# Gate blocks of a feed-forward layer evaluated in two runs of four, and three more row sums on ScalarE

## The edit

`JOBS` of steps 7 to 14 is laid out anew: the eight gate blocks stand in steps 7 and 11, four in each, where before two stood in each of steps 7, 9, 11 and 13. The up blocks, `q1`, `k1` and `v1` move with them. In steps 9, 11 and 13 of `ACT_SUMS` a 1 stands for a 0: ScalarE makes the row sums of four of the step's eight heads, which VectorE made before. The rest of the kernel is the same text; banks and waits follow from the order in `JOBS`.

```diff
-ACT_SUMS = (2, 2, 2, 2, 1, 1, 1, 0, 1, 0, 1, 0, 1, 0, 1, 2)
+ACT_SUMS = (2, 2, 2, 2, 1, 1, 1, 0, 1, 1, 1, 0, 1, 1, 1, 2)
...
     [("ln3T", 0), ("ln3T", 1), ("down", 3)],
-    [("wo1", 1), ("gate", 0), ("gate", 1)],
+    [("wo1", 1), ("gate", 0), ("gate", 1), ("gate", 2), ("gate", 3)],
     [("up", 0), ("up", 1), ("ln1T", 0), ("ln1T", 1)],
-    [("wo1", 2), ("gate", 2), ("gate", 3), ("q1", 0)],
-    [("up", 2), ("up", 3), ("q1", 1)],
-    [("wo1", 3), ("gate", 4), ("gate", 5)],
+    [("wo1", 2), ("up", 2), ("up", 3)],
+    [("q1", 0), ("q1", 1)],
+    [("wo1", 3), ("gate", 4), ("gate", 5), ("gate", 6), ("gate", 7)],
     [("up", 4), ("up", 5), ("k1", 0)],
-    [("k1", 1), ("gate", 6), ("gate", 7)],
-    [("up", 6), ("up", 7), ("v1", 0), ("wo2", 0)],
+    [("k1", 1), ("up", 6)],
+    [("up", 7), ("v1", 0), ("wo2", 0)],
     [("v1", 1), ("wo2", 1), ("down", 0)],
 ]
```

## What the kernel has to compute

```python
h1 = _ln(x, ln1_g, ln1_b)
x = _attn(h1, h1, a1_wq, a1_wk, a1_wv, a1_wo, a1_bo, d_q1, d_k1, d_v1, d_w1) + x
h2 = _ln(x, ln2_g, ln2_b)
x = _attn(h2, context, a2_wq, a2_wk, a2_wv, a2_wo, a2_bo, d_q2, d_k2, d_v2, d_w2) + x
h3 = _ln(x, ln3_g, ln3_b)
hg = h3 @ ff_w1 + ff_b1
a, g = jnp.split(hg, 2, axis=-1)
x = a * jax.nn.gelu(g, approximate=False) @ ff_w2 + ff_b2 + x
...
# inside _attn:
sim = jnp.einsum('bhid,bhjd->bhij', _fq(q, dq, 128.0, 8), _fq(k, dk, 128.0, 8)) * SCALE
attn = jax.nn.softmax(sim, axis=-1)
out = jnp.einsum('bhij,bhjd->bhid', _fq(attn, dw, 0.0, 8), _fq(v, dv, 128.0, 8))
```

## The kernel as it stood

| | us |
|---|---|
| median of 3 executions | 3125.11 (3123.76 to 3129.17) |
| profiled execution, its own time | 3117.04 |
| its span in the profile | 3115.2 |
| TensorE (PE) busy | 2649.0 (85%) |
| ScalarE (ACT) busy | 2327.2 (75%) |
| GpSimd (POOL) busy | 2238.5 (72%) |
| VectorE (DVE) busy | 2129.8 (68%) |

### Profiler output for the unedited kernel

How to read it: one execution, slowest core, us unless ns; L and a number is a source line. 1 busy time by engine, 2 the same in 40 slices (tenths; PEclk the granted TensorE clock), 3 DMA queues, 4 the chain that set the end, 5 groups by cost and what they waited for, 6 DMA issues and landing times.

```text
span 3115.2 us, 65505 instructions
## 1 busy us (share of the span) xinstructions
PE 2649.0 (85%) x16476; PEld 1973.3 (63%) x16476; DVE 2129.8 (68%) x4384; ACT 2327.2 (75%) x7930; POOL 2238.5 (72%) x4582
## 2 busy tenths in 40 slices
PE   2567888888888898888898888888888888988888
PEld 2345666666666666666666666666666666666666
DVE  3477777767777767777766777776777777667762
ACT  0467777878777778787787877787888777787772
POOL 0478787778777777877777877877787777777752
PEclk9778999999999999999999999999999999999999
DMA  2233333333333333333333333333333333333321
GB/s 86 48 69 68 66 68 68 68 68 75 68 65 68 75 64 72 72 65 67 72 68 68 75 68 66 69 78 67 66 77 66 68 68 72 62 77 66 70 42 28
DMA packets 617875, 209.88 MB, mean 67 GB/s; under 512 B 548304, under 2 KB 617296, under 8 KB 617296
## 3 DMA queue, kind: packets, MB, share of 16 engines
q1 hardware_dynamic: 617552, 207.06, 31.4%
HBM read 55.99 MB, written 16.78 MB: 23 GB/s over the span
## 4 chain that ended last, share of the span: by engine, by line
PE 32%; ACT 29%; POOL 14%; issue 12%; DVE 7%; DMA 4%; DVEq 0%; SPq 0%; POOLq 0%; ACTq 0%
ACT ex L597 16%; PE L L452 14%; POOL pn L952 12%; PE L L473 10%; ACT L597 5%; DMA pt<-pn 3%; PE S L533 3%; ACT gelu L625 2%; PE L L444 2%; PE O L549 2%; POOL rstd L966 1%; ACT h L632 1%; ACT xin L632 1%; DVE bn L875 1%; DVE negmax L747 1%
## 5 line engine op out<-in xcount | busy, mean ns | idle before, releaser
L952 POOL TENSOR_SCALAR pn<-ex,inv_total,inv_delta 128x128 uint8<-128x128 f32 x4096 | 1849.4, 470 | 677.3 <-DVE inv_total L779 665.7
L597 ACT ACTIVATE ex<-S,shift 128x128 f32<-128x128 f32 x4096 | 1286.4, 391 | 324.3 <-POOL pn L952 312.5
L747 DVE TENSOR_REDUCE negmax<-S 128x8 f32<-128x1024 f32 x512 | 617.5, 1206 | 135.1 <-PE S L533 126.3
L597 ACT ACTIVATION_READ_ACCUMULATOR ex<-S,shift 128x1 f32 x2176 | 510.1, 234 | 0.0
L473 PE MATMUL L<-w,y 128*128 128x256 f32 x2048 | 499.2, 400 | 3.4 <-DVE xb L849 1.7
L473 PEld LDWEIGHTS L<-w,y 128*128 128x128 f32 x2048 | 407.2, 203 | 64.5 <-DVE xb L849 3.1
L452 PE MATMUL L<-hf_hi,w_hi 128*128 128x512 f32 x1024 | 436.4, 426 | 2.0 <-DVE y L844 1.7
L452 PE MATMUL L<-hf_lo,w_hi 128*128 128x512 f32 x1024 | 404.7, 395 | 0.0
L452 PE MATMUL L<-hf_hi,w_lo 128*128 128x512 f32 x1024 | 404.6, 395 | 0.0
L533 PE MATMUL S<-km,qb 32*128 32x256 bf16 x2048 | 206.1, 278 | 222.2 <-ACT ex L597 217.3
L771 DVE TENSOR_REDUCE total<-ex 128x4 f32<-128x512 f32 (+1 forms) x352 | 307.1, 872 | 97.8 <-ACT ex L597 97.8
(11 more groups left out here) (98 smaller groups left out, 4427.1 us busy)
## 6 DMA issues: line engine op xcount, KB each, us to landing
xin<-in_x SPq DMA_DIRECT2D x32, 512.0 KB, 3.7
xr<-in_x SPq DMA_DIRECT2D x32, 512.0 KB, 3.8
xin<-in_ctx SPq DMA_DIRECT2D x32, 512.0 KB, 3.8
out<-xb SPq DMA_DIRECT2D x64, 256.0 KB, 2.2
pt<-pn SPq DMA_TRANSPOSE x512, 3.1
ex<-in_ff_w SPq DMA_DIRECT2D x2, 1024.0 KB
w<-in_ff_w SPq DMA_DIRECT2D x1, 1024.0 KB, 7.5
ex<-in_a_wq SPq DMA_DIRECT2D x2, 256.0 KB
```

The costliest lines, as they stand in the source:

```text
L597: last = act.activation(ex[:, r, h * P:(h + 1) * P], S[:, 2 * r + q, (h % 4) * P:(h % 4 + 1) * P], ACT.Exp, bias=shift[:, r, h:h + 1], sca ...
L747: dve.tensor_reduce(negmax[:, r, :], heads(S[:, 2 * r:2 * r + 2, :].rearrange("p a n -> p (a n)")), AX.X, ALU.max, negate=True).then_inc(m ...
L952: last = pool.tensor_scalar(low[:, h, :, 0], ex[:, r, h * P:(h + 1) * P], inv_total[:, r, h:h + 1], inv_delta[:, 4 * att + 3:4 * att + 4], ...
```

## Forecast, written ahead of the run

ScalarE and TensorE were taken to bound steps 7 to 14 in turn. Loads -159, sums +36, gate-block waits +50 and v1's move -48 gave -121 us: 3004 us, 8 times in 10 between 2945 and 3075.

## On the chip

New time over old: 0.975, so faster.

The changed kernel takes 3047.84 us (median of 4 executions, 3045.05 to 3049.39) against 3125.06 us: 77 us faster, a ratio of 0.975 with a 95% interval of 0.9733 to 0.9767. The forecast was 3004 us, range 2945 to 3075.

The account below looks back on a forecast made before the run.

Parts of the forecast that it names:

- 124 x 1.283 = 159 us, on the path: ScalarE, steps 7 to 14: halving the Gelu runs removes about 124 table loads of 1.283 us, 159 us, lying on the path.
- The sums cost 36 us: ScalarE's added row sums: four more cost a step 0.38 us, over 3 x 32 steps about 36 us.
- no bound: VectorE: relieved by as much as the sums cost ScalarE or more, but said not to bound the kernel.
- 50 us of waits for gate blocks: ScalarE in runs of four Gelus: 0.8 us idle per run awaiting the last gate block, 2 x 32 runs, about 50 us.
- v1 ahead of the waiting scores gains 48 us: v1's first half, ahead of scores awaiting step 14's exponentials: earlier eviction shrinks ScalarE's 6.35 us wait by 1.5 us, 48 us.
- the way to the slower side: Steps 8 and 12: Gelu runs delay exponentials, 3.5 us per run against 2.57 saved; +60 us, 3185 us; slower 0.09.
- everything but the loads: The terms besides the loads: sums +36, gate-block waits +50, v1's move -48 us.

## Looking back

### Why the prediction was right, and where its sum was not

The main cause of the 77 us is the one forecast: ScalarE loads its table 125 times instead of 249, 1.283 us each. Shown from both sides: with half of the Gelus replaced by identities of the same shape and with them half the loads taken out, order and sums as before, the old kernel fell from 3124.7 to 3009.9 us, by 115; with 128 loads and 64 tiny exponentials put back into the new schedule, the new kernel rose from 3047.8 to 3198.8 us, by 151. The path that the prediction named is borne out too: it said that TensorE stands idle 1.61 us before a set of scores because step 14's exponentials came late behind a load, and with half the loads in the old order these exponentials come 3.12 us sooner and the stand is gone. A part of the 115 us goes by way of TensorE's clock: an estimate from the mean granted clock of the profiled executions (0.957 over 3115.2 us before, 0.968 over 3008.4 us with half the loads) is 134 - 96 = 38 us at most; of the 151 us it is in the same way 60 at most (0.943 over 3190.3 us with the loads put back, 0.960 over 3047.6 us without).

The forecast, point by point:

- "124 x 1.283 = 159 us, on the path": right in kind, somewhat high. The loads were worth 115 us in the old schedule; in the new one, 177 us of added ScalarE work (13 of them the tiny exponentials) cost 151. The rest is hidden behind waits: where loads go, ScalarE waits longer for gate blocks (25 to 75 us in the old schedule with half the loads, 17 to 87 in the new one without the added loads).
- The Trainium skill, page "ScalarE: Activation LUTs", section "What ACT_TABLE_LOAD costs", gives 1283 ns for a load; the trace agrees, with a mean of 1283 ns. The same page of the Trainium skill adds about 1380 ns of drain, 2.66 us for a switch; by that, 124 switches would be an estimated 330 us. The trace shows no such gap (1.1 us of idle ahead of 63 loads in all), and the 115 and 151 us measured lie far below it.
- "The sums cost 36 us": wrong in count and in sign. The diff changes two steps, not three, and with the old sums put back the new kernel is 20 us slower, not faster. The step that failed was to price the sums on ScalarE alone and call VectorE "no bound". VectorE's sums of four heads in place of eight let normalisation start about 0.5 us sooner, and the exponentials two steps on, which wait for it, start 0.5 us sooner too. Behind step 9 that is given back by step 13; behind step 13 it lasts (step 15's exponentials at 44.85 instead of 45.35 us behind step 7, the next step 7 at 89.17 instead of 89.92).
- "50 us of waits for gate blocks": close. They grew by 62 us, 0.36 + 0.71 us in the run shown, since a block takes TensorE 1.4 us and a Gelu about 0.6.
- "v1 ahead of the waiting scores gains 48 us": not borne out. That swap alone, in the old kernel, took 3125.4 us against 3124.7. It brought step 0 forward by 0.65 us, and the next eight steps gave it back. In the new kernel, with one up block moved from step 13 back to step 14, which puts v1 behind the scores again as well, the kernel took 3068.1 us, 20 more; how much of that is v1's place there was not measured. The granted clock of 0.73 in the 6.2 us behind TensorE's stand of 1.61 us, partly the lower of its two levels, is no gain of the layout: it is 1.00 after the change, but also in the old order with half the loads.
- Left out of the sum: that exponentials then wait for normalisation, 3.09 us before step 10 and 2.61 us before step 15 in the iteration shown, where they did not wait before; with less before step 0, it is 76 us more in all. The prediction had this only as the way to the slower side.

So everything but the loads was forecast at +38 us and came to +38 us if it is reckoned at 125 loads (3047.8 against 3009.9), but to +74 at the old number (3198.8 against 3124.7, up to 18 of it the added exponentials and four loads more). So reckoned, the 44 us by which the forecast of 3004 us was too low are those of the loads, 159 us forecast and 115 measured. The agreement of the +38 us is luck: the sums have the other sign, v1's move alone was worth nothing in the old order, and the runs of four cost more than was allowed for. Reckoned at 125 loads, with the old sums the new schedule stands 58 us above the old one (3068.0 against 3009.9).

What stays open is how those 58 us divide between ScalarE's waits for gate blocks, the normalisation behind a run, and TensorE's uneven steps. Two tries to take the wait behind step 8 away, both with step 8's transposes first and with one more up block behind the scores of step 10, took 3119.9 and 3126.4 us. In each TensorE stood 2.50 us before these scores in place of 0.98, ran behind that at a granted clock below 0.8 instead of 1.00, and step 9's row sums came 2.9 us later, so that step 11's exponentials started 2.8 us later. Their mean granted clock was 0.942 over 3126.7 us and 0.939 over 3125.2 us against 0.960 over 3047.6 us; an estimate from these is that the clock made up at most 59 and 69 of the 72 and 79 us lost.

### What to carry to other kernels

Where one engine alternates between two functions with different tables, count the loads and ask what stands behind each; in this kernel most of their time was on the path (115 us of 159, 151 of 177), and grouping them gained more than the new order lost. Price the grouping by two runs, half the loads with the old order and the old loads with the new order: a stage in which the time falls does not name the cause, since stages that wait for each other can shift their gains. Work moved from an engine that "is no bound" to one that is can still gain, if a chain of waits runs through the first.

### What was not expected

- A stand of TensorE of 1.61 us (kernel before, step 14) was followed by a mean granted clock of 0.73 over the next 6.2 us, one of 2.50 us by 0.77 over 7.5 us, one of 0.98 us (changed kernel, step 8) by 1.00. The stand of 2.50 us comes from a kernel in which step 8 of the changed one was laid out anew, the two ln1 transposes first and its second up block moved on to step 9: a shorter wait of ScalarE before step 10, and yet 79 us slower (3126.4 against 3047.8 us).
- Handing four row sums of two steps per iteration to ScalarE, the engine whose time was being saved, made the kernel 20 us faster.
